# Moving one tile's normalisation from GpSimd to VectorE, and two tiles' variance from batch-norm statistics to squares on ScalarE

## The diff under test

GpSimd's share falls from three tiles to two (one fewer in slot 15 as well), and VectorE centers and rescales tiles 2 and 3. Tiles 2 and 3 get their sums with the residual, and their squares on ScalarE as tiles 0 and 1 do; batch-norm statistics and aggregates are gone. The negations of the sums of tiles 0 and 1 stand before `residual(2)`. GpSimd waits for all four squares before it forms `rstd`. A wait keeps ScalarE's first square behind GpSimd's reading of the earlier sums.

```diff
--- before.py
+++ after.py
@@ -46,10 +46,9 @@
 EPS = 1e-6
 RING = 4
 LOOP_FROM = 2
-POOL_J = 3
-LAST_POOL_J = (3, 1, 1)
+POOL_J = 2
+LAST_POOL_J = (2, 1, 1)
 TAIL = 2
-SQUARE_J = 2
 PROB_SCALE = 2.0 ** 15
 HIGH, LOW = 0, 1
 PASSES = ((HIGH, HIGH), (HIGH, LOW), (LOW, HIGH))
@@ -137,8 +136,6 @@
         s_sum = sb("s_sum", [M, 1])
         s_rec = sb("s_rec", [M, 1])
         s_by = sb("s_by", [M, 1])
-        stats = sb("stats", [P, RJ, 6])
-        mean_var = sb("mean_var", [P, RJ, 2])
         square_junk = sb("square_junk", [P, RJ, E])
         y_sum = sb("y_sum", [P, RJ])
         square_sum = sb("square_sum", [P, RJ])
@@ -219,11 +216,8 @@
         v_low = sem("v_low")
         pv_done = sem("pv_done")
         y_done = sem("y_done")
-        stats_done = sem("stats_done")
-        aggr_done = sem("aggr_done")
         var_ready = sem("var_ready")
         sums_negated = sem("sums_negated")
-        mean_negated = sem("mean_negated")
         squares_done = sem("squares_done")
         square_mean_done = sem("square_mean_done")
         rstd_done = sem("rstd_done")
@@ -261,9 +255,7 @@
 
         def negated(s, j):
 
-            if not isinstance(s, int) or s < B - 1:
-                return SQUARE_J * (s - 1) + j + 1
-            return SQUARE_J * (B - 2) + RJ * (s - B + 1) + j + 1
+            return RJ * (s - 1) + j + 1
 
         def s_bank(b):
 
@@ -612,6 +604,8 @@
 
                 def square(j):
 
+                    if j == 0 and is_in(s, 2, B + 1):
+                        act.wait_ge(square_mean_done, s - 1)
                     act.activation(square_junk[:, j], xbuf[:, kb, j, :], ACT.Square,
                                    bias=neg_mean[:, (k + 1) % 2, j:j + 1], accum_out=square_sum[:, j:j + 1])\
                         .then_inc(squares_done, 1)
@@ -654,14 +648,13 @@
                         act.wait_ge(sums_negated, negated(s, j))
                         square(j)
                 elif is_slot(s, B):
-                    act.wait_ge(square_mean_done, s - 1)
                     for j in range(RJ):
                         act.wait_ge(sums_negated, negated(s, j))
                         square(j)
                         if j == 1:
                             normalise()
                 elif is_in(s, 1, B - 1):
-                    for j in range(SQUARE_J):
+                    for j in range(RJ):
                         act.wait_ge(sums_negated, negated(s, j))
                         square(j)
 
@@ -813,16 +806,10 @@
 
                 def center(j):
 
-                    by, op = neg_mean[:, k % 2, j:j + 1], ALU.add
-                    if is_in(s, 2, B):
-                        dve.wait_ge(aggr_done, (RJ - SQUARE_J) * (s - 1))
-                        dve.wait_ge(mean_negated, s - 1)
-                        if j == RJ - 1:
-                            by, op = mean_var[:, j, 0:1], ALU.subtract
-                    else:
-                        dve.wait_ge(sums_negated, negated(s - 1, RJ - 1))
+                    dve.wait_ge(sums_negated, negated(s - 1, RJ - 1))
                     dve.wait_ge(obuf_free[k % 2], obuf_fills(k, r))
-                    dve.scalar_tensor_tensor(obuf[:, k % 2, j, :], xbuf[:, kn, j, :], by, gamma_all[:], op, ALU.mult)\
+                    dve.scalar_tensor_tensor(obuf[:, k % 2, j, :], xbuf[:, kn, j, :], neg_mean[:, k % 2, j:j + 1],
+                                             gamma_all[:], ALU.add, ALU.mult)\
                         .then_inc(dve_gamma, 1)
 
                 def rescale(j):
@@ -838,11 +825,10 @@
 
                 def residual(j):
 
-                    sum_too = j < SQUARE_J or not is_in(s, 1, B - 1)
                     dve.wait_ge(pv_done, RJ * (s - 1) + j + 1)
                     dve.scalar_tensor_tensor(xbuf[:, kb, j, :], (last_y_ps if is_slot(s, B) else y_ps)[j], back_y[:],
                                              xbuf[:, kb, j, :], ALU.mult, ALU.add,
-                                             accum_out=y_sum[:, j:j + 1] if sum_too else None).then_inc(y_done, 1)
+                                             accum_out=y_sum[:, j:j + 1]).then_inc(y_done, 1)
 
                 def negate(low, high):
 
@@ -850,10 +836,6 @@
                         dve.wait_ge(y_done, RJ * (s - 1) + j + 1)
                         dve.tensor_scalar(neg_mean[:, (k + 1) % 2, j:j + 1], y_sum[:, j:j + 1], -1.0 / E, None,
                                           ALU.mult).then_inc(sums_negated, 1)
-
-                def statistics(j):
-                    dve.wait_ge(y_done, RJ * (s - 1) + j + 1)
-                    dve.bn_stats(stats[:, j, :], xbuf[:, kb, j, :]).then_inc(stats_done, 1)
 
                 if is_in(s, 1, B):
                     softmax_bias(s - 1, (k - 1) % RING)
@@ -885,18 +867,10 @@
                 if is_in(s, 1, B - 2):
                     ctx_to_low(s + 2, k + 2)
                 if is_in(s, 1, B - 1):
+                    negate(0, 2)
                     residual(2)
-                    negate(0, SQUARE_J)
                     residual(3)
-                    statistics(2)
-                    dve.wait_ge(stats_done, (RJ - SQUARE_J) * (s - 1) + 1)
-                    statistics(3)
-                    dve.bn_aggr(mean_var[:, 2, :], stats[:, 2, :]).then_inc(aggr_done, 1)
-                    dve.wait_ge(stats_done, (RJ - SQUARE_J) * s)
-                    dve.wait_ge(aggr_done, (RJ - SQUARE_J) * s - 1)
-                    dve.tensor_scalar(neg_mean[:, (k + 1) % 2, 2:3], mean_var[:, 2:3, 0], -1.0, None, ALU.mult)\
-                        .then_inc(mean_negated, 1)
-                    dve.bn_aggr(mean_var[:, 3, :], stats[:, 3, :]).then_inc(aggr_done, 1)
+                    negate(2, 4)
                 if is_in(s, 0, B - 2):
                     key_bias(s + 2, (k + 2) % RING, r + (k + 2) // RING)
                 if is_slot(s, B - 1):
@@ -976,18 +950,11 @@
                     plus_beta()
                 if is_in(s, 1, B + 1):
 
-                    squares = SQUARE_J if is_in(s, 1, B - 1) else RJ
-                    pool.wait_ge(squares_done,
-                                 SQUARE_J * s if squares < RJ else SQUARE_J * (B - 2) + RJ * (s - B + 2))
-                    pool.tensor_tensor(square_mean[:, 0:squares], square_sum[:, 0:squares],
-                                       one_over_e[:, 0:squares], ALU.mult).then_inc(square_mean_done, 1)
-                    if squares < RJ:
-                        pool.wait_ge(aggr_done, (RJ - SQUARE_J) * s)
-                        pool.tensor_tensor(var_eps[:, squares:], mean_var[:, squares:, 1], eps_all[:, squares:],
-                                           ALU.add)
+                    pool.wait_ge(squares_done, RJ * s)
+                    pool.tensor_tensor(square_mean[:], square_sum[:], one_over_e[:], ALU.mult)\
+                        .then_inc(square_mean_done, 1)
                     pool.wait_ge(square_mean_done, s)
-                    pool.tensor_tensor(var_eps[:, 0:squares], square_mean[:, 0:squares], eps_all[:, 0:squares],
-                                       ALU.add).then_inc(var_ready, 1)
+                    pool.tensor_tensor(var_eps[:], square_mean[:], eps_all[:], ALU.add).then_inc(var_ready, 1)
                     if is_slot(s, B):
                         pool.wait_ge(dve_out, s - 2)
                     elif is_in(s, 2, B):
@@ -995,8 +962,6 @@
                     pool.wait_ge(var_ready, s)
                     pool.tensor_tensor(rstd[:, (k + 1) % 2], var_eps[:], minus_half[:], ALU.pow)\
                         .then_inc(rstd_done, 1)
-                    if squares < RJ:
-                        pool.wait_ge(mean_negated, s)
                     pool.wait_ge(rstd_done, s)
                     pool.tensor_tensor(shift[:], neg_mean[:, (k + 1) % 2, 0:POOL_J], rstd[:, (k + 1) % 2, 0:POOL_J],
                                        ALU.mult).then_inc(shift_done, 1)
```

## The computation

```python
q = einsum('bte,ef->btf', emb, Wq) + bq
k = einsum('bml,le->bme', latent, Wk) + bk
v = einsum('bml,le->bme', latent, Wv) + bv
w = einsum('bte,bme->btm', q, k) * (1.0 / sqrt(E))
w = softmax(w, axis=1)
x = einsum('btm,bme->bte', w, v) + emb
mu, var = mean(x, axis=-1), var(x, axis=-1)
return (x - mu) * rsqrt(var + EPS) * gamma + beta
```

## The kernel as it stood

| | |
|---|---|
| measured time | 229.74 us median (229.37 to 231.14) |
| profiled execution | 232.62 us, span 230.8 us |
| busy, share of the span | PE 86%, DVE 81%, POOL 75%, ACT 70% |
| chain that ended last | POOL 56%, issue 16%, DMA 9%, PE 7%, DVE 5% |
| L970 POOL, plus beta | x44, mean 1344 ns |
| L624 ACT, normalise a tile | x44, mean 805 ns |
| L615 ACT, square a tile | x36, mean 716 ns |
| L843 DVE, residual of a tile | x45, mean 741 ns |
| L825 DVE, center (98.82 to 192.34 us) | x8, mean 750 ns |

### Its profile

One profiled execution on the slowest core, in us unless ns is written; L12 is line 12 of the kernel. 1 busy time (PEld: TensorE's weight loads), 2 busy tenths in 40 slices (PEclk: granted clock), 3 DMA queues, 4 the chain that ended last, 5 costly groups with the idle time before them and its releaser, 6 DMA issues.

```text
span 230.8 us, 4222 instructions
## 1 busy us (share of the span) xinstructions
PE 197.4 (86%) x1168; PEld 120.6 (52%) x1168; DVE 187.6 (81%) x452; ACT 161.5 (70%) x343; POOL 173.4 (75%) x192
## 2 busy tenths in 40 slices
PE   4699599999999998999799989898999898999000
PEld 4546467657566565656455555555555555545000
DVE  0472845688989898979999898999898989869993
ACT  2426465589887888787887878787969696877610
POOL 1000100428999999999999999999999999999792
PEclk9769769999999999999999999999999999999855
DMA  6999976001364737364545555555455454040454
GB/s 152 295 209 293 351 263 227 0 4 23 159 217 172 227 162 226 159 216 170 203 182 203 182 203 182 203 182 203 182 203 182 182 183 182 3 182 1 182 191 173
DMA packets 11914, 41.04 MB, mean 178 GB/s; under 512 B 1022, under 2 KB 5886, under 8 KB 8062
## 3 DMA queue, kind: packets, MB, share of 16 engines
q1 hardware_dynamic: 11614, 40.37, 50.4%
q10 hardware_dynamic: 288, 0.52, 1.3%
HBM read 24.12 MB, written 16.78 MB: 177 GB/s over the span
## 4 chain that ended last, share of the span: by engine, by line
POOL 56%; issue 16%; DMA 9%; PE 7%; DVE 5%; DVEq 1%; ACT 1%; SPq 1%; POOLq 1%
POOL obuf L963 20%; POOL obuf L970 18%; DMA obuf<-in_ctx 8%; POOL rstd L996 6%; POOL v_part L956 6%; POOL square_mean L982 3%; PE g_ps L404 2%; PE s_ps L434 2%; DMA out<-obuf 2%; POOL var_eps L986 1%; POOL var_eps L989 1%; DVE obuf L832 1%; DVEq L78 1%; PE v_ps L393 1%; PE xT_ps L412 1%
## 5 line engine op out<-in xcount | busy, mean ns | idle before, releaser
L963 POOL TENSOR_TENSOR obuf<-obuf,gamma_all 128x512 f32<-128x512 f32 x44 | 61.0, 1411 | 1.6 <-ACT obuf L624 1.6
L970 POOL TENSOR_TENSOR obuf<-obuf,beta_all 128x512 f32<-128x512 f32 x44 | 57.9, 1344 | 0.1
L434 PE MATMUL s_ps<-xT,gT 128*120 128x512 f32 x120 | 54.7, 598 | 0.0
L426 PE MATMUL pv_ps<-v_part,prob_part 120*128 120x512 f16 x135 | 36.1, 381 | 7.6 <-DVE xbuf L843 3.0
L624 ACT ACTIVATE obuf<-xbuf,shift,rstd 128x512 f32<-128x512 f32 x44 | 32.8, 805 | 11.3 <-POOL shift L1001 11.3
L561 ACT ACTIVATE xT<-xT_ps 128x512 f32<-128x512 f32 x64 | 34.3, 588 | 5.1 <-PE xT_ps L412 5.1
L412 PEld LDWEIGHTS xT_ps<-ident,xbuf 128*128 128x128 f32 x256 | 30.4, 143 | 11.4 <-issue 8.6
L434 PEld LDWEIGHTS s_ps<-xT,gT 128*120 128x120 f32 x120 | 22.2, 186 | 24.8 <-issue 16.2
L412 PE MATMUL xT_ps<-ident,xbuf 128*128 128x128 f32 x256 | 34.2, 278 | 1.1 <-DMA xbuf<-in_x 0.9
L843 DVE SCALAR_TENSOR_TENSOR xbuf<-pv_ps,back_y,xbuf 128x512 f32<-128x512 f32 x45 | 32.4, 741 | 0.1
L956 POOL TENSOR_TENSOR v_part<-v_scaled,v_part 120x512 f16<-120x512 f32 x16 | 19.6, 1222 | 14.8 <-ACT v_part L594 14.3
(11 more groups left out here) (122 smaller groups left out, 278.0 us busy)
## 6 DMA issues: line engine op xcount, KB each, us to landing
xbuf<-in_x SPq DMA_DIRECT2D x16, 1024.0 KB, 4.8
out<-obuf SPq DMA_DIRECT2D x14, 1024.0 KB, 4.2
out<-obuf SPq DMA_DIRECT2D x8, 256.0 KB, 2.5
ctx_nat<-in_ctx SPq DMA_DIRECT2D x16, 120.0 KB, 4.3
obuf<-in_ctx SPq DMA_DIRECT2D x2, 960.0 KB, 15.5
wq_nat<-in_L_xattn_Wq SPq DMA_DIRECT2D x2, 512.0 KB, 8.9
wk_nat<-in_L_xattn_Wk SPq DMA_DIRECT2D x1, 512.0 KB, 5.8
wv<-in_L_xattn_Wv SPq DMA_DIRECT2D x1, 512.0 KB, 13.9
```

What stands on the lines that cost most here:

```text
L426: mm = pe.matmul(banks[j], prob_part[:, of_p, j * P:(j + 1) * P], v_part[:, k % 2, of_v, :], start=(n == 0), stop=(n == len(PASSES) - 1))
L434: mm = pe.matmul(s_bank(s)[0:M, :], gT[:, k % 2, e, :], xT[:, e, :], start=(e == 0), stop=(e == EC - 1))
L963: pool.tensor_tensor(obuf[:, k % 2, j, :], obuf[:, k % 2, j, :], gamma_all[:], ALU.mult)\
L970: done = pool.tensor_tensor(obuf[:, k % 2, j, :], obuf[:, k % 2, j, :], beta_all[:], ALU.add)
```

## Measured

New time over old: 1.0118, so slower.

The kernel takes 233.07 us (median of four, 232.40 to 233.56) against 230.38 us for the kernel before, measured beside it (229.37 to 231.14). The ratio is 1.0118, with a 95% interval of 1.006 to 1.0175: slower by about 1.2%, a small loss but clear of the noise.

A forecast was written before the change was run, and what follows sets the result against it. A loop through VectorE's rescales, the scores, transposes and copies was to bind: about 11.7 us plus 0.1 to 0.2 for late squares, 11.85 against 11.65 a slot, 2.7 us more over 13 slots: 232.4 us, range 225.0 to 236.5.

The forecast's parts named there:

- GpSimd no longer binds: GpSimd, middle slots: losing one gamma multiply (1.40 us) and one beta addition (1.34 us) drops it from 11.35 to about 8.7 us.
- VectorE has 10.7 to 11.4 us of work a slot, ScalarE about 10: Work per slot: VectorE near 10.7 us with a rescale of 0.74, 11.4 with one of 1.46; ScalarE near 10 us.
- A loop through the rescales, the first residual, the last product and the scores binds: Middle slots: this loop, from exponential to next exponential, sets the pace and becomes about 11.7 us.
- The loop closes through transposes, their copies and the next exponential: After the scores: transposes and copies add about 1.6 us to 9.1 us, making 10.7 us before, hidden under GpSimd.
- The first rescale starts free, the second sits behind a gamma multiply: VectorE's two rescales in the loop: 0.74 + 1.8 us instead of 1.56 for one, making the loop about 11.7 us.
- ScalarE's later squares hold up its copies of the transposes: ScalarE, after the scores: later squares delay the copies by another 0.1 to 0.2 us a slot.
- Thirteen slots grow alike: All 13 slots: each takes 11.85 us against 11.65, for 2.7 us more in total.
- The other side: VectorE's two rescales undisturbed, 1.5 us; loop near 10.8, slot 11.1 us, 7 us saved: 223 us; faster by over 1%: 0.28.

## Looking back

### Why the prediction was right

The main cause of the measured slowdown: the two rescales on VectorE, which stand ahead of the first residual and so ahead of the scores, collide with GpSimd's multiply by gamma. They take 2.42 us where two undisturbed ones take 1.41. With this and with the second centering, which stands in the same loop, the loop through VectorE and TensorE becomes 11.7 us a slot, a little longer than the 11.66 us at which GpSimd had held the kernel, and it holds from the first slots on, where the kernel before ran faster. When GpSimd's multiply was only made to wait until the rescales were done, with all work kept, the kernel took 219.6 us instead of 233.1, and the slot 10.75 us instead of 11.7.

The forecast was 232.4 us, slightly slower, and 233.07 us came. (The forecast added 2.7 us for 13 slots of 0.20 us, which make 2.6.) The collision and the change of bound were foreseen; that the number came so close owes something to luck, as several misses below offset each other. Point by point:

- **GpSimd no longer binds.** Forecast about 8.7 us of work a slot. Right in kind: its share of the chain went from 56% to 0%. It shows 9.38 us busy, because its multiplies now wait for VectorE (1757 ns each instead of 1403), and so does its subtraction for the low part of the values (1.67 us instead of 1.16); with the collision removed it is 8.26 us.
- **VectorE has 10.7 to 11.4 us of work a slot, ScalarE about 10.** VectorE's was put too high: it shows 10.35 us with the collision in it, and 9.62 with it removed. ScalarE's is right, 10.13 us.
- **A loop through the rescales, the first residual, the last product and the scores binds.** Right for this half: the chain runs over exactly these, and VectorE waits 1.2 us a slot for the scores. With the added squares kept and only the order changed, the kernel gained 13.5 us, so ScalarE's work did not set the pace. Giving VectorE its old statistics beside its second tile added 0.21 us a slot, although they are 1.9 us of work, so the amount of VectorE's work did not either.
- **The loop closes through transposes, their copies and the next exponential; it was 10.7 us before and grows by the rescales alone.** Wrong. It closes through VectorE's maximum, bias and two centerings: in one slot the exponential's sum was ready at 120.69 us and VectorE took it up at 121.02, behind the second centering. From the maximum to the end of the scores it took 10.34 us before, about 10.45 with the step to the next maximum, and not 10.7; and the second centering, which the forecast counted as work but not in the loop, added 0.41 us to it beside the 0.87 of the rescales. The start was too long by about what the growth left out, so the sum of 11.7 us came out by luck.
- **The first rescale starts free, the second sits behind a gamma multiply, 0.74 + 1.8 us.** Right: 0.74 and 1.76 us, 2.42 for the pair, as their starts overlap. The Trainium skill, page "SBUF — State Buffer", section "SBUF: two separate sides", says that VectorE and GpSimd share one port pair of SBUF as "an exclusive lock, not a bandwidth split", which a VectorE instruction with two SBUF inputs and a GpSimd instruction reading SBUF take for their whole length. The traces agree: the rescale waits behind a multiply by gamma (1.76 us instead of 0.74), the centering does behind a GpSimd subtraction where that one begins first (2.12 us a pair instead of 1.42), while the residual, one of whose inputs is in PSUM, keeps its 0.74 us beside GpSimd's multiplies and additions.
- **ScalarE's later squares hold up its copies of the transposes for another 0.1 to 0.2 us.** Wrong. The first copy starts about 0.63 us after its transposes begin, before (118.69 and 119.32 us) as after (118.30 and 118.94), and the slot is 11.7 us, not 11.85. This term was about 2 us of the forecast 2.7.
- **Thirteen slots grow alike.** Wrong, and it made up for the miss above. The scores followed each other 0.06 to 0.07 us more slowly in eleven of the thirteen intervals, 0.7 us in all. The other 2.1 us of the 2.85 come from the first two, which took 10.53 and 10.99 us before and 11.95 and 11.71 after. In the kernel before, GpSimd's first multiply started at 54.77 us, just behind the first rescale, which took its undisturbed 0.74 us; GpSimd had not yet fallen behind, and the scores reached its pace only in the third interval (11.59 us). With GpSimd's old share and the squares of all four tiles on ScalarE, the first two were short too (10.67 and 11.10 us). In the kernel after, the rescales collide from slot 2 on (2.42 us for the pair that starts at 52.43 us). Why the start was faster before is read from these timelines; no run tested it by itself. The total was near for partly wrong reasons.
- **The other side: if the two rescales run undisturbed, 223 us.** The mechanism was sound and underpriced. It needed one wait on GpSimd and gave 219.6 us, at 10.75 us a slot instead of the assumed 11.1. VectorE was busy 9.62 us of a slot and waited 0.9 us for the scores, and TensorE was busy through all 10.72 us of it: TensorE is the next bound.

The change has two parts, and the runs price them: VectorE's second tile alone, statistics kept, took 234.96 us against 229.87; squares for statistics alone took 229.58 against 229.88. Together 233.07 against 230.38: with the second tile on VectorE, the squares take back about 2 us of the 5 that it costs.

### What to carry to other kernels

When work moves from GpSimd to VectorE, price not its length but where it lands in VectorE's queue and which GpSimd instruction runs beside it there; a mean of 1.46 us for an instruction that can take 0.74 is a sign that the order between the two engines is worth a wait. An engine with 0% of the chain can still set the time through the instructions that it makes longer. And a bound that has to build up a backlog leaves the first turns short, as here 10.53 and 10.99 us, and one inside the loop does not: compare the start as well as the middle. Do it by the instruction that does the work (here the scores), as one that stands in a busy queue can move against it by 1.3 us and feign a change.

### What was not expected of the hardware

Less work made the kernel slower: with ScalarE's squares of two tiles cut to 32 columns it took 241.8 us instead of 233.1, as a GpSimd instruction of 1.15 us then began 0.25 us before a centering on VectorE instead of after it, and the pair of centerings went from 1.42 to 2.12 us in every slot. In the kernel after the two engines took turns instruction by instruction (rescale, gamma, rescale, gamma), although both had the next one ready (GpSimd's second tile came from ScalarE at 123.49 us, and its first multiply ended at 124.66): the rescales took 0.74 and 1.76 us, and the two multiplies 3.48 us where they take 2.51 alone.
